# Tied attention: scores of two units in one run over four row groups, and a new order of the side work

**Trace summary.** One profiled execution on the slowest core, in us unless ns is written; L12 is line 12 of the kernel. 1 busy time (PEld: TensorE's weight loads), 2 busy tenths in 40 slices (PEclk: granted clock), 3 DMA queues, 4 the chain that ended last, 5 costly groups with the idle time before them and its releaser, 6 DMA issues. The chain is left out here.

```text
span 1210.6 us, 21455 instructions
## 1 busy us (share of the span) xinstructions
PE 915.9 (76%) x7784; PEld 763.3 (63%) x7784; DVE 681.3 (56%) x1560; ACT 454.3 (38%) x847; POOL 415.9 (34%) x395
## 2 busy tenths in 40 slices
PE   0793388888875433999927999999999999907776
PEld 0452277677764332888716999898998999803343
DVE  3409588999874620212224566666666665537865
ACT  0223245455542251111113445445454554317621
POOL 2008444444432464700024344353444432110024
PEclk9976689999985555999965999999999999957767
DMA  9300000000004213545200000000000000000002
GB/s 186 106 1 0 1 2 2 0 0 0 0 1 148 84 38 104 188 153 176 89 19 10 1 11 4 7 10 0 8 0 8 5 1 1 1 0 1 1 24 51
DMA packets 33076, 43.54 MB, mean 36 GB/s; under 512 B 8944, under 2 KB 27394, under 8 KB 33028
## 3 DMA queue, kind: packets, MB, share of 16 engines
q1 hardware_dynamic: 23536, 33.67, 9.4%
q0 software_dynamic: 8256, 8.34, 2.7%
q10 hardware_dynamic: 1236, 0.91, 0.3%
HBM read 34.21 MB, written 9.04 MB: 36 GB/s over the span
## 5 line engine op out<-in xcount | busy, mean ns | idle before, releaser
L1556 DVE TENSOR_TENSOR ta_o_lo<-ps,ta_o_hi 128x552 fp32r<-128x552 f32 x128 | 93.7, 732 | 138.6 <-ACT ta_o_hi L1418 138.6
L1418 ACT ACTIVATE ta_o_hi<-ps 128x552 fp32r<-128x552 f32 x128 | 81.4, 636 | 211.3 <-PE ps L1347 211.3
L1364 PE MATMUL ps<-ta_o_hi,tied_w_hi 128*128 128x276 f32 x512 | 155.1, 303 | 0.4 <-DVE ta_o_lo L1556 0.4
L1366 PE MATMUL ps<-ta_o_hi,tied_w_lo 128*128 128x276 f32 x512 | 148.4, 290 | 0.0
L1365 PE MATMUL ps<-ta_o_lo,tied_w_hi 128*128 128x276 f32 x512 | 148.4, 290 | 0.0
L1682 POOL TENSOR_TENSOR ta_e<-ta_e,ta_rc 69x552 f32<-69x552 f32 x64 | 71.0, 1109 | 157.0 <-DVE ta_rc L1544 156.8
L706 POOL TENSOR_TENSOR at_e<-at_e,at_rc 69x552 f32<-69x552 f32 x64 | 69.5, 1106 | 96.3 <-DVE at_rc L656 96.3
L1364 PEld LDWEIGHTS ps<-ta_o_hi,tied_w_hi 128*128 128x128 f32 x512 | 96.8, 189 | 6.6 <-issue 6.1
L1365 PEld LDWEIGHTS ps<-ta_o_lo,tied_w_hi 128*128 128x128 f32 x512 | 97.1, 190 | 0.0
L1366 PEld LDWEIGHTS ps<-ta_o_hi,tied_w_lo 128*128 128x128 f32 x512 | 96.8, 189 | 0.0
L1345 PE MATMUL ps<-ta_at_hi,ta_xhi 69*128 69x276 f32 x256 | 78.3, 306 | 6.7 <-DVE ta_at_lo L1549 3.8
(11 more groups left out here) (248 smaller groups left out, 2178.5 us busy)
## 6 DMA issues: line engine op xcount, KB each, us to landing
w<-in_L_ffn_W SPq DMA_DIRECT2D x16, 1024.0 KB, 8.0
ex_tied_w<-in_L_attn_weight POOLq DMA_DIRECT2D x4, 1024.0 KB, 9.3
img_hi<-in_x SPq DMA_DIRECT2D x4, 576.0 KB, 11.7
expert_rows<-zero SPq DMA_DIRECT2D x4, 552.0 KB
ex_x<-expert_rows SPq DMA_DIRECT2D x8, 276.0 KB
expert_outputs<-ex_y SPq DMA_DIRECT2D x8, 276.0 KB
img_lo<-in_x SPq DMA_DIRECT2D x2, 576.0 KB, 18.4
out<-H SPq DMA_DIRECT2D x8, 144.0 KB
```

Source lines behind the costliest of these rows:

```text
L1364: pe.matmul(o, w_hi, o_hi, start=(g == 0 and t == 0), stop=False)
L1366: x = pe.matmul(o, w_lo, o_hi, start=False, stop=(g == 3 and t == 7))
L1418: return act.activation(dst, src, ACT.Copy)
L1556: dve.tensor_tensor(r(ol), vb[:, :, 0:CW].rearrange("p j (h t) -> p j h t", h=4), r(oh), ALU.subtract).then_inc(s_ol, 1)
```

**Timings so far.**

| what | before |
|---|---|
| time, median of 3 runs | 1213.73 us (1211.93 to 1215.57) |
| time of the profiled execution | 1212.33 us |
| span of the profiled execution | 1210.6 us |
| PE busy in the span | 915.9 us (76%) |
| tied attention, 643 to 1060 us of the span | 417.00 us, of which PE 396.01 us busy |
| the same stretch: DVE, ACT, POOL busy | 250.43, 194.93, 159.55 us |
| the same stretch: granted clock of TensorE | 0.98 of full speed |

**Task.**

```python
def _L1_attn_ref(x, weight):            # x: (32, 69, 256), weight: (4096, 256)
    b, t, c = x.shape
    nh = 16
    hs = c // nh                        # 16
    y = x.reshape(b, t, nh, hs).transpose(0, 2, 1, 3)
    scores = jnp.einsum('bhtk,bhsk->bhts', y, y) / math.sqrt(hs)
    attn = jax.nn.softmax(scores, axis=-1)
    o = jnp.einsum('bhts,bsc->bhtc', attn, x)
    o = o.transpose(0, 2, 1, 3).reshape(b, t, nh * c)
    return o @ weight
...
h = h + _L1_attn_ref(_layernorm(h, axis=-1), L1_attn_weight)
```

**Change tried.** The scores of two units (heads in both halves of a block of 128 features) are made in one run of eight fp32 matmuls over four row groups, in four banks, instead of two runs of four over two row groups. Two of these banks are also those of the turned weights. ScalarE takes the exponentials of such a run in two pieces. The turned units are no longer followed by scores, but by the first three products of `times_w`; `front` and `back` come behind these and are followed by one product more. `back` moves one unit later. The scores stand behind the first half of `weigh`, in four of eight units. The side work of VectorE moves between its two copies of values, the small tiles of statistics become pairs, and GpSimd's reciprocal roots move ahead of its division. Not shown below are the same renaming to pairs in the functions that use these tiles, and the order behind the last quad.

```diff
--- before.py
+++ after.py
-        st = sb("ta_st", [NT, 2, 6])
-        mv = sb("ta_mv", [NT, 2, 2])
-        rs = sb("ta_rs", [NT, 2])
-        nm = sb("ta_nm", [NT, 2])
+        st = two("ta_st", [NT, 2, 6])
+        mv = two("ta_mv", [NT, 2, 2])
+        rs = two("ta_rs", [NT, 2])
+        nm = two("ta_nm", [NT, 2])
...
-        sc = k.ps[:, 0:2, :]
-        tb = k.ps[:, 2:4, :]
+        sc = k.ps[:, 0:4, :]
+        tb = k.ps[:, 0:2, :]
         vb = k.ps[:, 4:6, :]
         wb = [k.bank[6], k.bank[7]]
...
-        def later(Q, u, d):
-
-            if u + d < 8:
-                return Q, u + d
-            if isinstance(Q, int) and Q == LAST:
-                return None
-            return Q + 1, u + d - 8
-
         def unit(Q, u):
             return Q * 8 + u
+
+        PLACE = (0, 2, 1, 3, 4, 6, 5, 7)
+        EB = (0, 2, 1, 3, 0, 1, 2, 3)
+
+        def done(Q, u):
+
+            return Q * 8 + (PLACE[u] + 1)
+
+        def following(Q, u, nxt):
+            if u < 7:
+                return Q, u + 1
+            return (Q + 1, 0) if nxt else None
...
-            def scores(Q, u):
-                g, p = u // 2, u % 2
-                n = unit(Q, u)
+            def scores(Q, m, p):
                 pe.wait_ge(s_yd, Q * 2 + (p + 1))
-                if not zero(n):
-                    pe.wait_ge(s_exp, n)
                 for j in range(2):
                     t = NT * (2 * p + j)
-                    for r in range(2):
-                        rows = slice(64 * (g % 2) + 32 * r, 64 * (g % 2) + 32 * r + 32)
+                    for r in range(4):
+                        rows = slice(32 * r, 32 * r + 32)
                         x = pe.matmul(sc[0:NT, r, W2T * j:W2T * j + W2T].rearrange("p (e t) -> p e t", e=2),
-                                      yT[rows, g // 2, t:t + NT], yd[rows, g // 2, :, t:t + NT],
-                                      start=True, stop=True)
+                                      yT[rows, m, t:t + NT], yd[rows, m, :, t:t + NT], start=True, stop=True)
                 x.then_inc(s_S, 1)
 
             def turn(Q, u):
                 n = unit(Q, u)
+                if u in (0, 4):
+                    pe.wait_ge(s_exp, done(Q, u + 3))
+                if u == 3:
+                    pe.wait_ge(s_exp, done(Q, 6))
+                if u == 7 and not (isinstance(Q, int) and Q == LAST):
+                    pe.wait_ge(s_exp, done(Q + 1, 2))
                 pe.wait_ge(s_nrm, n + 1)
                 if not zero(n):
                     pe.wait_ge(s_al, n)
                 for j in range(2):
                     for h in range(4):
                         o = W2T * j + CW * (h // 2) + NT * (h % 2)
-                        x = pe.transpose(tb[0:NT, j, NT * h:NT * h + NT], eb[u % 4][:, o:o + NT],
+                        x = pe.transpose(tb[0:NT, j, NT * h:NT * h + NT], eb[EB[u]][:, o:o + NT],
                                          k.ident[0:NT, 0:NT])
                 x.then_inc(s_T, 1)
...
-            def times_w(Q, u, part):
+            def times_w(Q, u, t0, t1):
 
                 e, g = u % 2, (u // 2 - 1) % 4
-                if e == 0:
-
-                    pe.wait_ge(s_ol, unit(Q, u) * 2 - 1 + part)
-                if part == 0 and g == 0 and not zero(Q):
+                if e == 0 and t0 == 0:
+                    pe.wait_ge(s_ol, unit(Q, u) * 2 - 1)
+                if e == 0 and t1 == 8:
+                    pe.wait_ge(s_ol, unit(Q, u) * 2)
+                if t0 == 0 and g == 0 and not zero(Q):
                     pe.wait_ge(s_wT[e], Q)
-                for t in (range(3), range(3, 8))[part]:
+                for t in range(t0, t1):
...
-                    bk = not first and u in (2, 3)
+                    bk = not first and u in (3, 4)
                     turn(Q, u)
-                    n2 = later(Q, u, 2)
-                    if n2:
-                        scores(*n2)
+                    if w:
+                        times_w(Q, u, 0, 3)
                     if fr or bk:
                         pe.wait_ge(s_ol, n * 2)
                     if fr:
                         front(Q + 1, u - 5)
                     if bk:
-                        back(Q - 1, u - 2)
-                    if w:
-                        times_w(Q, u, 0)
+                        back(Q - 1, u - 3)
+                    if fr or bk:
+                        times_w(Q, u, 3, 4)
                     pe.wait_ge(s_al, n + 1)
                     if u < 2:
                         pe.wait_ge(s_xl, Q * 2 + (u + 1))
                     if fr:
                         pe.wait_ge(s_yT, Q * 2 + (u - 2))
                     if bk:
-                        pe.wait_ge(s_add, Q * 2 + (u - 3))
+                        pe.wait_ge(s_add, Q * 2 + (u - 4))
                     weigh(Q, u, 0)
+                    if u in (2, 3):
+                        scores(Q, 1, u - 2)
+                    if nxt and u in (6, 7):
+                        scores(Q + 1, 0, u - 6)
                     if w:
-                        times_w(Q, u, 1)
+                        times_w(Q, u, 4 if fr or bk else 3, 8)
                     weigh(Q, u, 1)
 
             front(0, 0)
             pe.wait_ge(s_yT, 1)
             front(0, 1)
-            scores(0, 0)
-            scores(0, 1)
+            scores(0, 0, 0)
+            pe.wait_ge(s_exp, 2)
+            scores(0, 0, 1)
             all_quads(pe, quad)
...
-            def exps(Q, u):
-                act.wait_ge(s_S, unit(Q, u) + 1)
-                act.activation(eb[u % 4][:].rearrange("p (c t) -> p c t", c=2), sc[0:NT, :, 0:CW], ACT.Exp,
-                               scale=HD ** -0.5).then_inc(s_exp, 1)
+            def exps(Q, m, p):
+                act.wait_ge(s_S, Q * 4 + (2 * m + p + 1))
+                for a in range(2):
+                    act.activation(eb[EB[4 * m + 2 * a + p]][:].rearrange("p (c t) -> p c t", c=2),
+                                   sc[0:NT, 2 * a:2 * a + 2, 0:CW], ACT.Exp, scale=HD ** -0.5).then_inc(s_exp, 1)
...
                     turned(Q, u)
-                    n2 = later(Q, u, 2)
-                    if n2:
-                        exps(*n2)
                     if nxt and u in (5, 6):
                         turned_tokens(Q + 1, u - 5)
                     if nxt and u == 7:
@@ -1484,8 +1491,12 @@
                     values(Q, u, 0)
                     if not first and u in (6, 7):
                         next_y(Q - 1, u - 6)
-                    if nxt and u in (3, 5):
-                        norm_x(Q + 1, (u - 3) // 2)
+                    if u in (2, 3):
+                        exps(Q, 1, u - 2)
+                    if nxt and u in (6, 7):
+                        exps(Q + 1, 0, u - 6)
+                    if nxt and u in (4, 5):
+                        norm_x(Q + 1, u - 4)
...
                     turned(Q, u)
-                    n1 = later(Q, u, 1)
-                    if not first and u in (2, 3):
-                        add(Q - 1, u - 2)
+                    if not first and u in (3, 4):
+                        add(Q - 1, u - 3)
+                    n1 = following(Q, u, nxt)
                     if n1:
                         sums(*n1)
-                    if nxt and u in (3, 5):
-                        ln_shift(Q + 1, (u - 3) // 2)
-                    if not first and u in (6, 7):
-                        next_shift(Q - 1, u - 6)
                     values(Q, u, 0)
-                    if nxt and u in (1, 3):
-                        add_rows(Q + 1, (u - 1) // 2)
-                    if nxt and u in (2, 4):
-                        ln_stats(Q + 1, (u - 2) // 2)
-                    if not first and u in (6, 7):
-                        next_max(Q - 1, u - 6)
+                    if nxt and u in (1, 2):
+                        add_rows(Q + 1, u - 1)
+                    if nxt and u in (2, 3):
+                        ln_stats(Q + 1, u - 2)
+                    if nxt and u in (3, 4):
+                        ln_shift(Q + 1, u - 3)
                     if not first and u in (5, 6):
-                        next_stats(Q - 1, u - 5)
+                        next_shift(Q - 1, u - 5)
+                    if not first and u in (4, 5):
+                        next_stats(Q - 1, u - 4)
+                    if not first and u == 7:
+                        next_max(Q - 1, 0)
+                        next_max(Q - 1, 1)
                     values(Q, u, 1)
-                    if not first and u in (5, 6):
-                        next_var(Q - 1, u - 5)
...
+                    if nxt and u in (3, 4):
+                        rstd(Q + 1, u - 3)
+                    if not first and u in (5, 6):
+                        next_rstd(Q - 1, u - 5)
+                    n1 = following(Q, u, nxt)
                     if n1:
...
-                    if nxt and u in (2, 4):
-                        rstd(Q + 1, (u - 2) // 2)
-                    if not first and u in (5, 6):
-                        next_rstd(Q - 1, u - 5)
```

(89 more changed lines are left out.)

**Effect.** Run time went up by 0.66%.

| what | before | after |
|---|---|---|
| time, median of 4 runs | 1213.14 us (1211.93 to 1215.57) | 1221.69 us (1219.26 to 1223.15) |
| ratio to before, 95% interval | | 1.0066, 1.0043 to 1.0089 |
| span of the profiled execution | 1210.6 us | 1217.5 us |
| first turning of tokens to last `back` | 630.0 to 1062.2 us | 629.8 to 1072.3 us |
| PE busy in the span | 915.9 us (76%) | 907.2 us (75%) |

The change costs 8.5 us, though TensorE is busy 8.7 us less over the span, at the same granted clock in the tied attention (0.98). The tied attention is 10 us longer; some 3 us come back behind its last `back`.

What follows compares the result with a forecast made beforehand. TensorE was taken to bound the tied attention, 396 of 417 us busy, so only its work and waits count. Saved 34 and 5 us, paid 30, about 9 us less: 1205 us, range 1194 to 1215.

Steps and rivals of the forecast that it cites:

- the term for copies left uncovered: In the tied attention's units, TensorE waits for copies no longer hidden: 20 us in 36 units, 10 us in 28 others.
- 5 us of small waits that would go: In the tied attention, small waits of the kernel before, where copies would be left uncovered, disappear: about 5 us saved.
- What was booked as saved, 34 us: In the tied attention, about 20 us from merged scores and 14 us from waits of the two kinds of turning.
- The merged scores save 20 us.: Scores in the tied attention: 64 runs, 44 us, become 32 runs, 23 us; with overlap at the ends, about 20 us saved.
- The waits ahead of front and back go, 14 us.: Waits of both turnings for the values' low part, 7.7 and 6.3 us, go because three products now precede them.
- The side work fits and costs nothing.: VectorE's side work fits in the gap between its two copies of values, at no cost.
- The strongest way to the other side: Longer waits for turned weights pile up with VectorE's side work, 0.3 us in each of 64 units: 1224 us; slower 0.12.

**Why the prediction was wrong.**

The forecast was 1205 us, 9 us less; the kernel took 8.5 us more, a ratio of 1.0066.

The main cause: the change takes work and waits of TensorE out of stretches that are as long as the copies on ScalarE and VectorE take, so that other waits come up in the same place. In units without front or back, the scores of 0.62 us had filled the time in which the turned weights are copied. Without them TensorE waits for that copy, 23.2 us recorded after against 3.8 before, and such a unit takes 5.99 us instead of 5.90. With six matmuls, 0.76 us, added to that wait in two units of seven quads, the kernel took 1.0045 of the time before, no more than the changed kernel's 1.0066, and 9.4 us of the recorded wait were gone. With the scores of two row groups put back alone, the kernel took 1.0033, and a quad was equally long, 52.56 against 52.57 us. With the low part of the turned weights used last in the changed kernel, so that four matmuls go into the wait, it took 0.9990.

The step that failed is the term for copies left uncovered. The forecast had 0.5 us and some tenths in each of 36 units, and 0.2 or 0.5 us in 28 others, 30 us in all, or 25 after 5 us of small waits that would go. It saw the mechanism and made it too small: the traces show 6.8 us a quad, some 54 us over eight quads. What was booked as saved, 34 us, did come, and more: 5.9 us a quad, some 47 us.

Per quad, worked out from the medians of each stretch of TensorE's work before and after:

| stretch | us a quad |
|---|---|
| scores, eight runs against four | -2.4 |
| turning | -1.0 |
| waits ahead of front and back | -2.5 |
| in front of the first half of `weigh`, beyond the products that moved there | +5.1 |
| first half of `weigh` | +0.85 |
| second part of `times_w` | +0.7 |
| second half of `weigh` | +0.2 |

That is 5.9 us removed and 6.8 paid, and gives the 0.9 us by which a quad is longer. The last quad, from its first turning to the last `back`, is longer by 2.8 us, and the end behind the last `back`, 145.2 us against 148.4, gives part back.

Point by point:

- *0.5 us of uncovered copying in 36 units, and 0.2 or 0.5 us in 28: 30 us in all.* In medians over the six quads of the loop, the waits in front of `weigh`, less 0.38 us for each product, are 0.88, 1.02, 1.02 and 0.77 us in units 0, 1, 2 and 7, about 0.8 us in the two with back and 0.3 us in the two with front. Over 8 quads for the first four and 7 for the others, that is 45 us, the four units without front or back of the first and the last quad not counted. The forecast took the time from the end of the turning to the end of the low part, 1.65 us, and set three products, 1.14 us, against it: 0.5 us. In the changed kernel the products begin 0.12 us sooner after the turning than the scores did (stretches of 0.47 and 0.59 us), and the first matmul starts only 0.23 us after the low part is done (862.17 and 862.40 us); 0.5, 0.12 and 0.23 us make nearly all of the 0.88 of unit 0. Behind this come 1.7 us a quad that the sum did not have. About half is around the four merged runs of scores: where they stand now, the matmul ahead of a run takes 0.09 us more and the first product behind it 0.10 us more. The rest stands behind waits, the new ones in front of `weigh` and one for the low part of the values in units 4 and 5.
- *The merged scores save 20 us.* Right in TensorE's time: 8 x 0.62 us down to 4 x 0.63, and 0.70 us recorded for a run of sixteen instructions over four row groups. But these matmuls had covered copies. On top of the new side work alone (0.9956), merging the scores without moving front and back made the kernel 1.9% slower (1.0150): no unit became shorter by more than 0.07 us, and four runs of 0.63 us a quad were added in other places. Beside the front and back already moved, it gave nothing either (1.0033 without it, 1.0066 with it; in the traces the quads are equal and the last quad is 1.4 us longer).
- *The waits ahead of front and back go, 14 us.* They went: 9.0 and 6.3 us before, 1.4 and 0 after. But behind them came a new wait in the same units, because front and back write the banks that the values need next, and only one product of 0.38 us covers VectorE's addition of 0.68 us with its 0.24 us of waiting. From this product to `weigh` it takes 1.15 and 1.20 us in the two units with back, where the forecast had 0.38 and 0.5. The new side work and this move together were 1.0033, the side work alone 0.9956: the move costs 0.8% here. With front and back given banks of their own, the changed kernel took 0.9922, 1.4% less. This is the second cause, and it is shown.
- *The side work fits and costs nothing.* Right, and better: alone it makes the kernel 0.44% faster (ratio 0.9956, 0.9941 to 0.9971). The strongest way to the other side was given as pile-up with the side work; slower it became, but not by that way.

The Trainium skill, page "TensorEngine Tiling (Array Packing)", section "PSUM Bottleneck", says that tiling speeds up TensorE and not the evacuation of PSUM, and that the copy may become the bottleneck. The runs here agree: over four row groups the scores of a quad fell from 8 x 0.62 to 4 x 0.63 us, and the quad kept its length, 52.56 us without and 52.57 with the merged run. The copy that TensorE waits for is that of the turned weights here, not that of the scores.

**What to carry to other kernels.**

Where an engine is busy for 95% of a stage, as TensorE was here (396 of 417 us), and its idle time is short, its work may still be filler for a chain of copies as long as it. Before booking matmuls as saved time, add up the unit along the chain (matmul, high part, low part, next matmul, twice a unit) and compare it with the unit's length. Here a unit of 5.90 us took 5.99 us after it had lost 0.62 us of matmuls, and the same 5.99 when 0.76 us of others were added.

What covers a copy can be spent only once: eight products a unit stood against the copies of the turned weights, of the values and of front or back, and moving three of them from one to another moved the wait along. What helped was to take a copy out of the chain, by a bank of its own (1.4%) or by using the late operand last (0.8%).

**What the runs showed of the hardware.**

A run of sixteen fp32 instructions over four row groups took 0.63 us from its start to the start of the next matmul, the same as eight over two row groups (0.62 us). Here twice the work was free in TensorE's time, though not in the kernel's.

After a wait of TensorE for the low part of the turned weights, the next matmul's recorded start came 0.23 us after the end of VectorE's instruction that released it (862.17 and 862.40 us), and it then took 0.23 us to the second matmul instead of 0.13 (862.40 and 862.63 us). Such a wait thus costs some 0.1 us beyond itself: with it, the first half of `weigh` took 0.84 to 0.87 us against 0.77 without.

Where the scores follow, it is 0.95 or 0.96 us, and this is a cost of its own. With merged scores and front and back ahead of the products, the first half of `weigh` starts in unit 6 without a wait and takes 0.85 us:

```profile
853.61 0.29 PE L1351 MATMUL ps<-ta_at_lo,ta_xhi 69*128 69x276 f32 x1
853.74 0.28 PE L1352 MATMUL ps<-ta_at_hi,ta_xlo 69*128 69x276 f32 x1
853.96 0.70 PE L1318 MATMUL ps<-ta_yheads,ta_yT 32*69 32x138 f32 x16
854.59 0.39 PE L1370 MATMUL ps<-ta_o_hi,tied_w_hi 128*128 128x276 f32 x1
854.82 0.28 PE L1371 MATMUL ps<-ta_o_lo,tied_w_hi 128*128 128x276 f32 x1
```

The last matmul ahead of the scores takes 0.22 us from start to start and the first product behind them 0.23 us, where such a matmul takes 0.13 us in a running sequence. So a merged run cost some 0.8 us where it stood between `weigh` and `times_w`, and not 0.63. Behind the turning, the first product took 0.21 us.
